# Causal masks that open the score banks, and score tiles of a pair side by side

## The edit

Each mask becomes the first matmul of its tile. It is now as wide as the tile (128 to 512 columns, bf16), its moving operand a row of zeros with the 128 mask columns in the middle, which GpSimd prepares once. The score matmul adds to it and closes the bank. The waits for a free bank move from the score matmul to the mask. In the loop both masks of a pair stand first, then both score matmuls, one on each row half.

```diff
+        mask_row = sb("mask_row", [P, T], BF16)
+        s_mask = sem("s_mask")
...
             pool.memset(blank[:, :], 0.0).then_inc(s_blank, 1)
+            pool.memset(mask_row[:, :], 0.0).then_inc(s_blank, 1)
...
             embed(0)
+            pool.wait_ge(s_blank, 2)
+            pool.wait_ge(s_cb, 1)
+            pool.tensor_copy(mask_row[:, 2 * P:3 * P], mask).then_inc(s_mask, 1)
...
-            def score_tile(b, q):
-
-                if q == 0:
-                    pe.wait_ge(g_sb.sem, g_sb.at(b))
+            def mask_tile(b, q):
+
                 if q >= 2:
                     pe.wait_ge(exped.sem, exped.at(b, q - 1))
                 elif has(b - 2):
                     pe.wait_ge(gelued.sem, gelued.at(b - 2, q + 3))
                 elif has(b - 1):
                     pe.wait_ge(exped.sem, exped.at(b - 1, q + 3))
                 n = (q + 1) * P
+                at = 2 * P - key_at(q, q)
+                pe.matmul(bS[q % 2][:, 0:n], ident_b, mask_row[:, at:at + n], start=True, stop=False)
+
+            def score_tile(b, q):
+
+                if q == 0:
+                    pe.wait_ge(g_sb.sem, g_sb.at(b))
+                n = (q + 1) * P
                 rows = slice((q % 2) * D, (q % 2) * D + D)
                 at = (q // 2) * P
-                pe.matmul(bS[q % 2][:, 0:n], gT[rows, at:at + P], xT[rows, 0:n], start=True, stop=False)
-
-            def mask_tile(q):
-
-                at = key_at(q, q)
-                pe.matmul(bS[q % 2][:, at:at + P], ident_b, mask, start=False, stop=True).then_inc(scored.sem, 1)
+                pe.matmul(bS[q % 2][:, 0:n], gT[rows, at:at + P], xT[rows, 0:n], start=False, stop=True)\
+                    .then_inc(scored.sem, 1)
...
                 if has(i):
+                    mask_tile(i, 0)
+                    mask_tile(i, 1)
                     score_tile(i, 0)
-                    mask_tile(0)
                     score_tile(i, 1)
-                    mask_tile(1)
...
                     turn_probs(i, 0)
-                    score_tile(i, 2)
-                    mask_tile(2)
+                    mask_tile(i, 2)
                 if peeled(i, 0):
                     keep_clock(2)
                 if has(i):
+                    mask_tile(i, 3)
+                    score_tile(i, 2)
                     score_tile(i, 3)
-                    mask_tile(3)
...
             pe.wait_ge(s_cb, 1)
+            pe.wait_ge(s_mask, 1)
```

## What the kernel has to compute

```python
h = W[x] + positions                                  # (8, 512, 64)
q, k, v = split(layernorm(h) @ W_qkv + b_qkv)
scores = einsum('btd,bsd->bts', q, k) / sqrt(64)
weights = softmax(where(causal, scores, -inf))
h = h + einsum('bts,bsd->btd', weights, v) @ W_proj + b_proj
n = layernorm(h)
probs = softmax(n @ router_w.T); keep the top 2, rescaled to sum 1
h = h + n + sum over e of combine[:, e] * (gelu(n @ w1[e] + b1[e]) @ w2[e] + b2[e])
```

## The kernel as it stood

| | before |
|---|---|
| time, median of 3 runs | 162.92 us (162.88 to 163.36) |
| profiled execution, its own time | 164.3 us |
| profiled execution, span | 162.5 us |
| busy: PE, DVE, ACT, POOL | 143.9, 106.7, 91.4, 82.9 us |
| granted TensorE clock, mean | 0.955 |
| score matmuls bS (L555), 64 of them | 25.7 us busy, 481 ns each |
| PE before the router logits, idle for ACT x2T | 3.7 us in 7 waits, longest 0.7 |
| weight loads of the scores, idle for ACT hg (L425) | 1.3 us in 4 waits |

### Its profile

The page is one execution under the profiler, slowest core; times in us unless marked ns, Lnnn a source line. Parts: engine busy times, 40 slices in busy tenths (PEclk is TensorE's granted clock), DMA queues, the critical chain, the costliest instruction groups (busy, mean ns, idle before and its releaser), DMA issues.

```text
span 162.5 us, 3258 instructions
## 1 busy us (share of the span) xinstructions
PE 143.9 (89%) x840; PEld 83.0 (51%) x842; DVE 106.7 (66%) x543; ACT 91.4 (56%) x177; POOL 82.9 (51%) x115
## 2 busy tenths in 40 slices
PE   6992996895989899989998999899989998976991
PEld 1541434634665475547545764576366545635540
DVE  2317323356729986888698879868985868592761
ACT  0311316325388577767775776677569846871830
POOL 3757737759742784488448746873640240043000
PEclk9999999997599999999999999999999999996598
DMA  4610100100000001101110001010100010010011
GB/s 100 181 19 2 24 8 4 24 10 0 18 16 4 2 10 24 32 0 20 18 32 0 20 16 34 0 24 8 32 0 0 6 29 0 4 32 0 0 32 32
DMA packets 7966, 3.33 MB, mean 21 GB/s; under 512 B 7122, under 2 KB 7314, under 8 KB 7954
## 3 DMA queue, kind: packets, MB, share of 16 engines
q1 hardware_dynamic: 6544, 1.68, 4.5%
q0 software_dynamic: 1024, 1.05, 3.3%
q10 hardware_dynamic: 386, 0.46, 1.0%
HBM read 2.14 MB, written 1.05 MB: 20 GB/s over the span
## 4 chain that ended last, share of the span: by engine, by line
PE 56%; issue 14%; POOL 12%; DVE 7%; DMA 6%; ACT 2%; POOLq 1%; DVEq 0%; ACTq 0%
PE bS L555 10%; PE bY L669 9%; DMA rows<-table,ids_now 5%; POOL rows L293 4%; PE bS L635 4%; PE bO L581 4%; PE bS L636 4%; PE bX L576 4%; PE bM L615 3%; POOL rstd L311 3%; PE bM L607 3%; ACT x2T L404 2%; PE bT L530 2%; PE bG L539 2%; PE bS L560 2%
## 5 line engine op out<-in xcount | busy, mean ns | idle before, releaser
L293 POOL DMA_INDIRECT rows<-table,ids_now x32 | 33.4, 1044 | 9.4 <-issue 8.5
L311 POOL TENSOR_TENSOR rstd<-var,powers 128x4 f32<-128x4 f32 x16 | 16.6, 1039 | 29.2 <-DVE var L843 29.1
L555 PE MATMUL bS<-xT,gT 64*128 64x128 f32 (+3 forms) x64 | 25.7, 481 | 0.0
L411 ACT ACTIVATE probs<-bS,row_max 128x128 f32<-128x128 f32 (+3 forms) x32 | 16.8, 524 | 15.1 <-DVE row_max L869 15.0
L418 ACT ACTIVATE pT<-bX 128x128 f32<-128x128 f32 (+3 forms) x32 | 14.0, 436 | 18.0 <-PE bX L576 17.9
L425 ACT ACTIVATE hg<-bS,b_col 128x512 f32<-128x512 f32 x32 | 21.1, 690 | 2.2 <-PE bS L636 1.9
L869 DVE TENSOR_REDUCE row_max<-bS 128x1 f32<-128x128 f32 (+3 forms) x32 | 15.3, 485 | 6.1 <-PE bS L560 6.0
L669 PE MATMUL bY<-hs,w_sb 128*64 128x256 f32 x128 | 19.3, 408 | 0.0
L635 PE MATMUL bS<-x2T,w_hi 128*128 128x512 f32 x32 | 18.3, 570 | 0.0
L440 ACT ACT_TABLE_LOAD x14 | 18.0, 1283 | 0.2
L576 PE MATMUL bX<-cf,probs 128*128 128x128 f32 x80 | 16.1, 303 | 1.5 <-ACT pT L418 1.2
(11 more groups left out here) (114 smaller groups left out, 253.8 us busy)
## 6 DMA issues: line engine op xcount, KB each, us to landing
out<-stream SPq DMA_DIRECT2D x8, 128.0 KB, 2.0
rows<-table,ids_now POOLq DMA_INDIRECT x32
cb_f<-const_b ACTq DMA_DIRECT2D x1, 384.0 KB, 4.1
w_f<-w SPq DMA_DIRECT2D x2, 128.0 KB
cf<-const SPq DMA_DIRECT2D x1, 196.0 KB, 2.5
b_f<-b SPq DMA_DIRECT2D x9, 2.0 KB
w_sb<-w SPq DMA_DIRECT2D x1, 128.0 KB
wqkv<-w_qkv ACTq DMA_DIRECT2D x1, 48.0 KB
```

The source lines that it names most:

```text
L293: pool.indirect_dma_start(out=rows[:, q, :], out_offset=None, in_=table, in_offset=bass.IndirectOffsetOnAxis(ap=ids_now[:, q:q + 1], axis= ...
L311: pool.tensor_tensor(n["rstd"][:, :], n["var"][:, :], powers[:, 0:Q], ALU.pow).then_inc(mine.sem, 1)
L411: act.activation(probs[:, q, 0:n], bS[q % 2][:, 0:n], ACT.Exp, bias=row_max[:, q:q + 1])\
L555: pe.matmul(bS[q % 2][:, 0:n], gT[rows, at:at + P], xT[rows, 0:n], start=True, stop=False)
```

## Expected

TensorE and a cross-engine chain through score tiles 2 and 3, row transposes, x2T, router logits and routing bound the loop; 0.3 us in each of six or so full iterations, 1.8 us, gave 164.7 us, 8 times in 10 between 162.7 and 166.7.

## Measured

Run time went up by 1.6%.

The changed kernel took 166.04 us (median; 165.36 to 166.49) against 163.14 us for the kernel before (162.88 to 164.26): a ratio of 1.0161, 95% interval 1.0100 to 1.0222. It is slower, by 1.0 to 2.2%. Times of all runs are medians of all executions, while ratios leave out executions in a slower state, longer at a lower granted clock, which any kernel can show. The profiled execution took 166.17 us beside 164.3, its span grew from 162.5 to 164.3 us, and its mean granted clock is 0.955 as before.

A forecast was written before the change was run, and what follows sets the result against it.

The forecast's parts named there:

- scores 2 and 3 side by side: TensorE, steady loop: row halves overlap in part, an estimated 1.55 us for 0.84 + 1.05.
- the half microsecond of standing still: TensorE idles from the end of mask 2 to 85.33, because mask 3 waits for exp 1: about half a microsecond.
- the one through exp 2: Softmax chain: tile 2 complete at about 86.4 instead of 85.6, exp 2 ends near 87.6, x2T 0.3 us late.
- the one through TensorE: Pair of tiles 2 and 3 ends near 87.1 instead of 86.83, 0.3 us late; without overlap 87.45, 0.6 late.
- the mask of tile 3, put at 0.22 us: TensorE, after the wait for exp 1: the 512-column mask costs about 0.22 us, like the 512-column bf16 matmul.
- Tiles 0 and 1 about nothing: Loop, tiles 0 and 1: the early wait for the second GELU bank eats what the overlap saves, about nothing.
- The way to the other side: Pair takes as long as its longer tile, 0.2 us early per iteration, plus 0.16 saved: about 161 us; faster 0.17.

## Looking back

### Why the prediction was right, and where its steps were off

The forecast was slower: 164.7 us, between 162.7 and 166.7, by 0.3 us in each of six full iterations. Measured were 166.04 against 163.14 us, a ratio of 1.0161 (1.0100 to 1.0222); in the profiled executions the span grew by 1.8 us, the forecast sum, and the last loop iterations by 0.36 us (15.54 to 15.90). That the sum comes out exactly is in part luck: the trace has five intervals longer by 0.28 to 0.37 us, 1.6 us together, and 0.2 us ahead of them. The medians moved by 2.9 us, more than forecast; the profiled execution of the kernel before (164.3 us) is the slowest of its four.

Some names first: exp 1 and exp 2 are ScalarE's exponentials of tiles 1 and 2; gT is ScalarE's copy that feeds an iteration's scores, and marks are counted from its start; the row transposes are TensorE's four transposes of the normalised rows, and x2T is ScalarE's copy of their result, which the router logits wait for.

**Main cause.** The mask of tile 3 opens its bank, so it waits until ScalarE has read the previous tile there (exp 1, done at about 85.73), and it stands on TensorE ahead of the scores of tile 2, which need no such wait. Counted from the end of the transpose of tile 0, tile 2 is complete 1.96 us later (85.06 to 87.02) instead of about 1.0 (84.62 to 85.62). Its row maximum and its exponential are late by the same, exp 2 by 0.94 us. Before, x2T started 1.06 us after exp 2, because it waited for TensorE; back to back the two start 0.48 us apart. So 0.58 us of the 0.94 was slack, and x2T, which feeds the router and so the rest of the iteration, starts 0.36 us later, as much as the interval grew. This was shown by filling the wait: with a 0.43 us step of the second expert layer moved from ahead of the transpose of tile 0 to behind the mask of tile 2, x2T came 0.43 us earlier, the interval fell from 15.90 to 15.46, and the time was that of the kernel before (ratio 0.9976, 0.9933 to 1.0019). The same move in the kernel before gave nothing (1.0013, 0.9966 to 1.0059).

**The saving is real, and it pays for the masks.** The prediction estimated 1.55 us for scores 2 and 3 side by side. They took 1.06, against 0.84 + 1.05 one behind the other: that term of the sum was mis-sized. The Trainium skill, page "TensorEngine Tiling (Array Packing)", section "Key Properties", says that different tiles of the array can load weights and multiply in parallel; this trace agrees, by that 1.06. Because of this overlap, TensorE's path through the pair was not 0.3 us late, as the prediction had it: the row transposes behind the pair start 6.82 us after gT, against 6.78. The overlap had nearly paid for the half microsecond of standing still and for the wider masks; with the 0.70 us that x2T starts behind the row transposes where it waits for them, this path alone would have x2T start at about 7.52 (an estimate), against 7.42 before and 7.78 measured. Of the two paths to x2T that the prediction costed, the one through exp 2 was right (0.3 forecast, 0.36 measured), the one through TensorE wrong. In the right one two small errors nearly cancel: the mask of tile 3, put at 0.22 us, took 0.39 from the end of its wait to the start of the scores (85.78 to 86.17), and x2T starts 0.10 us before exp 2 ends (88.12 against 88.22), not at its end.

**Both halves of the change lose when done alone, on different paths.** With wide opening masks and no tiles side by side, exp 2 is back in time (6.39 us after gT; before 6.36), but the row transposes start at 7.07 instead of 6.78, and the ratio is 1.0149 (1.0053 to 1.0246). With tiles side by side and narrow masks behind them, the row transposes start at 6.52, but exp 2 at 7.26, and the ratio is 1.0143 (1.0062 to 1.0224). So putting tiles 2 and 3 of the changed kernel back one behind the other does not bring the time back (1.0081, 1.0038 to 1.0125): it removes the wait and also the overlap that pays for the masks. The theory that the late tile 2 is the whole price, and that the kernel would be back near its old time without it, fell there. The price of the wide masks, 0.31 us from the end of the first transpose to the end of the row transposes, is 0.17 in the pair (2.38 instead of 2.21 us) and 0.14 in the row transposes that follow (0.60 instead of 0.46).

**Tiles 0 and 1 about nothing.** The forecast said that the early wait for the second GELU bank eats what the overlap saves there. The expert matmul behind the pair starts 2.96 to 2.98 us after gT, before 2.97 to 3.00; with these two tiles put back the interval is 15.95 instead of 15.90. That held.

**The way to the other side.** The prediction said that a pair as short as its longer tile would give about 161 us. That condition came true, 1.06 against 1.05, and the kernel still got slower: the step priced TensorE alone and left out that x2T also waits behind exp 2, a path that the same text had just costed. Even TensorE's path was not early (6.82 against 6.78), with the mask at 0.39 us instead of 0.22. Only with the wait filled did the overlap show in the trace, as 15.46 instead of 15.54 us per iteration; in time the ratio 0.9976 (0.9933 to 1.0019) can't be told from no change.

What stays open: the device times of both sets of runs scatter by more than 1%, so the kernels with one pair put back (1.0081 and 1.0093) can't be told by time alone from the changed kernel (1.0161, from another set); the reading rests on one trace of each. The ratios of the two halves alone rest on three executions each. And of the 2.9 us between the medians the traces account for 1.8: they show no place for the rest, while in the later sets the kernel before took 163.77 and 164.19 us instead of 163.14.

### What to carry to other kernels

When an instruction that opens a buffer is moved ahead of work that does not need that buffer, its wait moves with it; ask what stood between the old place and the end of the wait, and put other ready work there. Cost every path to the next shared step: here TensorE's path got 0.8 us of overlap and the step still started later, because the step's engine had another instruction queued ahead of it that hung on the delayed tile. When a change has two parts, do each alone: here each costs about as much as both, and the sum of two single effects would have misled.

### What the runs showed of the hardware

- Two fp32 score tiles with 64-row contractions, on rows 0 to 63 and 64 to 127 with nothing between them, took 1.06 us where the longer alone takes 1.05 (tiles 0 and 1: 0.63 us, where they took 0.41 and 0.63 before); all four of their weight loads lie between 86.10 and 86.40. Side by side they cost the shorter tile nothing either: its scores were complete 0.85 us after the pair's start in the chain (0.84 alone).
- The full-height matmul right behind a score tile takes about 0.10 to 0.14 us longer than behind a bf16 mask: 0.32 against 0.22 for the 512-column expert matmul (bG), 0.60 against 0.46 for the four row transposes. Before, the narrow mask showed such a delay itself: 0.16 us for 128 bf16 columns behind a score tile, while a mask of the same size behind another full-height matmul showed 0.06 us with wide masks alone, and two narrow masks in a row behind a pair 0.22 us with tiles side by side alone. By these numbers, putting the masks first did not remove this cost but handed it to the next instruction. Why the delay arises is not shown. The rows only add that the weight loads differ: with wide masks alone the first load of the row transposes starts together with their first matmul (86.16), before it started 0.05 us ahead of it (86.62 and 86.67), while the mask still ran.
